# Turning every subtile of the first layernorm on TensorE, and adding up the keys on GpSimd

**Trace summary.** How to read it: one execution, slowest core, us unless ns; L and a number is a source line. 1 busy time by engine, 2 the same in 40 slices (tenths; PEclk the granted TensorE clock), 3 DMA queues, 4 the chain that set the end, 5 groups by cost and what they waited for, 6 DMA issues and landing times.

```text
span 1576.4 us, 19289 instructions; the slowest of 8 cores (1561.8 to 1576.4 us)
## 1 busy us (share of the span) xinstructions
PE 1512.9 (96%) x7080; PEld 689.4 (44%) x7080; DVE 612.0 (39%) x943; ACT 461.6 (29%) x693; POOL 10.9 (1%) x24
## 2 busy tenths in 40 slices
PE   6988849999999999999999999999999999999999
PEld 4433314444444444444444444444444444444444
DVE  6776227557767788878820110110100101101101
ACT  3666200154455444434022032031140130220320
POOL 0000000000000000000000000000000000000000
PEclk9999879999999999999999999999999999999999
DMA  9399570275645454779631111111201201200101
GB/s 294 112 248 232 124 140 1 75 166 151 158 134 160 144 151 112 177 157 222 121 107 34 41 61 40 46 48 48 87 0 54 80 15 46 74 7 36 64 14 40
DMA packets 131514, 158.59 MB, mean 101 GB/s; under 512 B 94048, under 2 KB 94048, under 8 KB 128352
## 3 DMA queue, kind: packets, MB, share of 16 engines
q1 hardware_dynamic: 128544, 132.20, 29.1%
q0 software_dynamic: 2880, 25.17, 9.0%
HBM read 109.12 MB, written 50.33 MB: 101 GB/s over the span
## 4 chain that ended last, share of the span: by engine, by line
PE 83%; DMA 7%; DVE 5%; issue 2%; SPq 1%; ACT 1%; DVEq 0%; ACTq 0%; POOLq 0%
PE psum L382 28%; PE psum L374 25%; PE psum L249 13%; PE psum L471 5%; PE psum L315 4%; PE psum L292 3%; DMA ln<-ln_tm 3%; DMA w<-w1t 2%; SPq L1062 1%; DMA bv_b<-cst_bc 1%; DVE w L1002 1%; PE psum L363 1%; DVE bn L727 1%; PE psum L355 1%; PE psum L346 1%
## 5 line engine op out<-in xcount | busy, mean ns | idle before, releaser
L382 PE MATMUL psum<-w,h_sb 128*128 128x512 bf16 x2048 | 443.3, 379 | 1.3 <-DVE w L1002 1.3
L374 PE MATMUL psum<-l3c,w 128*128 128x512 bf16 x2048 | 443.7, 379 | 0.3 <-ACT h_sb L668 0.3
L668 ACT ACTIVATE h_sb<-psum,cf 128x512 bf16<-128x512 f32 x256 | 175.2, 687 | 651.4 <-PE psum L374 651.4
L382 PEld LDWEIGHTS psum<-w,h_sb 128*128 128x128 bf16 x2048 | 200.3, 98 | 243.2 <-issue 1.8
L374 PEld LDWEIGHTS psum<-l3c,w 128*128 128x128 bf16 x2048 | 200.3, 98 | 242.2 <-issue 0.8
L1020 DVE TENSOR_TENSOR outc<-psum,x_sb 128x512 f32<-128x512 f32 x64 | 43.9, 691 | 645.3 <-PE psum L382 644.8
L315 PE MATMUL psum<-keys,ln_tm 128*128 128x512 bf16 x512 | 114.5, 386 | 23.2 <-DVE gt L818 23.2
L292 PE MATMUL psum<-wk_sb,ln 128*128 128x512 bf16 x448 | 105.8, 400 | 18.8 <-DMA ln<-ln_tm 17.1
L249 PE MATMUL psum<-ln,wu_sb 128*128 128x512 bf16 x512 | 118.7, 379 | 0.0
L471 PE MATMUL psum<-wo_sb,prod 128*128 128x512 bf16 x512 | 116.5, 379 | 2.2 <-ACT ub L627 1.4
L249 PE MATMUL psum<-ln,wq_sb 128*128 128x512 bf16 x512 | 113.1, 379 | 0.0
(11 more groups left out here) (89 smaller groups left out, 787.1 us busy)
## 6 DMA issues: line engine op xcount, KB each, us to landing
x_sb<-x_d SPq DMA_DIRECT2D x8, 2048.0 KB, 8.8
out<-outc SPq DMA_DIRECT2D x64, 256.0 KB, 2.0
xa<-x SPq DMA_DIRECT2D x6, 2048.0 KB, 10.8
ln_d<-ln_tm SPq DMA_DIRECT2D x8, 1024.0 KB, 13.0
xr<-x SPq DMA_DIRECT2D x4, 2048.0 KB, 11.9
x_sb<-x SPq DMA_DIRECT2D x4, 2048.0 KB, 13.9
w<-w1t POOLq DMA_DIRECT2D x8, 1024.0 KB, 9.7
x_d<-xr SPq DMA_DIRECT2D x4, 2048.0 KB, 9.4
```

Source lines behind the costliest of these rows:

```text
L374: mm = e.matmul(b, w[:, k * 512 + (jc % 4) * 128:k * 512 + (jc % 4 + 1) * 128], ch(l3c[t % 2], k), start=(k == 0), stop=(k == 7), skip_gro ...
L382: return e.matmul(bank(b), h_sb[:, jc * T + u * 128:jc * T + (u + 1) * 128], w2_sb[jc // 4][:, (jc % 4) * D + hf * 512:(jc % 4) * D + (hf ...
L668: e.activation(h_sb[:, jc * T:(jc + 1) * T], bank(bank_of[("h", t, jc)]), AF.Gelu, bias=b1s[:, jc:jc + 1]).then_inc(a_h, 1)
```

**Starting point.**

| | before |
|---|---|
| time, median of 3 | 1576.76 us |
| the profiled execution: time | 1578.64 us |
| its span (slowest core, core 6) | 1576.4 us |
| spans of the 8 cores | 1561.8 to 1576.4 us |
| busy, share of span: TensorE, VectorE, ScalarE, GpSimd | 96%, 39%, 29%, 1% |

**Reference program.**

```python
def layer(x):                                # x [8, 4096, 1024] f32, D = 1024
    a = layernorm(x)                         # eps 1e-5, no weights
    q = relu(heads(a @ Wq + bq)); k = relu(heads(a @ Wk + bk))   # 16 heads of 64
    v = heads(a @ Wv + bv);       u = a @ Wu + bu
    kv = einsum('bhnd,bhne->bhde', k, v)     # a sum over all 4096 rows
    kv = clip(abs(kv), 0.01, 100) * sign(kv)
    o = merge(einsum('bhnd,bhde->bhne', q, kv))
    o = layernorm(o) * ln_w + ln_b
    x = x + ((u * o) @ Wo + bo)
    return x + ffn(layernorm(x))             # 1024 -> 4096 -> 1024, weights with low-rank terms
```

**Modification.** TensorE turns all 32 subtiles. The turn of subtile u + 1 stands between the two key halves of subtile u, and ScalarE copies the turned subtile out of PSUM after the two small activations for the reciprocal deviation (`rstd1`) and before relu and the normalisation. The transposing DMAs of tiles 2 to 7 go. VectorE's statistics for a later subtile move from ahead of the first half's eviction to behind it. GpSimd adds each subtile's keys to a f32 sum `ks` and casts it once at the end; it also splits bv, which is loaded early into a place of its own. VectorE's reductions go. In the first 60 us the first subtile of tile 1 is loaded ahead of the last quarter of Wk, and its statistics, turn and relu stand in another order. The declarations of tiles and semaphores are left out here.

```diff
@@ -253,9 +250,14 @@
         def turned(t, u):
 
             n = 4 * t + u
-            e.wait_ge(v_ln, n + 1)
+            if t < 2:
+                e.wait_ge(v_ln, n + 1)
+            else:
+                e.wait_ge(a_ln, n - 7)
             if n >= 2:
                 e.wait_ge(a_tr, 2 * n - 2)
+            if n in (8, 9):
+                e.wait_ge(a_g, 2 * n - 2)
             for k in range(8):
                 b = (0 if n % 2 else 6) + k // 4
                 mm = e.matmul(bank(b, (k % 4) * 128, 128),
...
@@ -282,10 +284,7 @@
         def key_chunk(t, u):
 
             n = keyed(t, u) - 2
-            if t == 1:
-                e.wait_ge(a_tr, 2 * (4 + u) + 2)
-            else:
-                e.wait_ge(d_tr[t % 2][u], 16 * (t // 2))
+            e.wait_ge(a_tr, 2 * (4 * t + u) + 2)
             for hf in (0, 1):
                 e.wait_ge(v_k, n + hf - 3)
                 for k in range(8):
@@ -294,14 +293,20 @@
                                   wk_sb[:, k * D + hf * 512:k * D + (hf + 1) * 512],
                                   start=(k == 0), stop=(k == 7), skip_group_check=True)
                 mm.then_inc(p_k, 1)
+                if hf == 0 and u < 3:
+                    turned(t, u + 1)
+                elif hf == 0 and 2 <= t < 7:
+                    turned(t + 1, 0)
 
...
@@ -400,14 +406,13 @@
         for qd in range(1, 4):
             for u in range(4):
                 key_quarter(u, qd)
-        turned(1, 0)
-        turned(1, 1)
+                if qd == 3 and u == 1:
+                    turned(1, 0)
         for u in range(4):
             key_chunk(1, u)
-            if u < 2:
-                turned(1, u + 2)
         for i in range(8):
             gram(0, i)
+        turned(2, 0)
         for t in range(2, NT):
             for u in range(4):
                 key_chunk(t, u)
...
@@ -557,18 +564,18 @@
         turned(0, 3)
         cast_w(1)
         cast_w(2)
+        rstd1(4)
         cast_w(3)
-        rstd1(4)
+        turned(1, 0)
         rstd1(5)
-        turned(1, 0)
         relu_k(0, 0)
-        relu_k(0, 1)
         turned(1, 1)
         rstd1(6)
+        relu_k(0, 1)
         relu_k(0, 2)
-        relu_k(0, 3)
         turned(1, 2)
         rstd1(7)
+        relu_k(0, 3)
         relu_k(1, 0)
         turned(1, 3)
         relu_k(1, 1)
@@ -578,13 +585,15 @@
             rstd1(8 + i)
             evict_g(i)
             norm1(8 + i)
-        for t in range(2, NT):
-            for u in range(4):
-                if t < 6:
-                    rstd1(4 * t + 8 + u)
-                relu_k(t, u)
-                if t < 6:
-                    norm1(4 * t + 8 + u)
+        turned(2, 0)
+        for c in range(24):
+            if 3 <= c < 19:
+                rstd1(13 + c)
+            if c < 23:
+                turned(2 + (c + 1) // 4, (c + 1) % 4)
+            relu_k(2 + c // 4, c % 4)
+            if 3 <= c < 19:
+                norm1(13 + c)
 
...
-        def sum_rest(c):
-            if c == 0:
-                e.wait_ge(a_k, 32)
-            e.wait_ge(v_ks, 8 + max(c - 1, 0))
-            e.reduce_sum(ksr[c % 2][:], held(0, 6)[:, c * 128:(c + 1) * 128, :],
-                         axis=mybir.AxisListType.X).then_inc(v_kt, 1)
-            e.wait_ge(v_kt, 8 + c + 1)
-            e.tensor_add(ksb[:, c * 128:(c + 1) * 128], ksr[c % 2][:],
-                         ks1[:, c * 128:(c + 1) * 128]).then_inc(v_ks, 1)
 
...
+        evict_half(1, 2, 1)
+        sums1(2, 1)
+        evict_half(1, 3, 0)
+        evict_half(1, 3, 1)
         for i in range(8):
-            sums1(2 + i // 4, i % 4)
-            sum_first(i)
             shift1(2 + i // 4, i % 4)
-        for t in range(2, NT):
-            for u in range(4):
-                if t < 6:
-                    sums1(t + 2, u)
-                evict_half(t, u, 0)
-                if t < 6:
-                    shift1(t + 2, u)
-                evict_half(t, u, 1)
-        e.wait_ge(d_bv, 16)
-        e.tensor_copy(bvh[:], bv_b[:]).then_inc(v_bv, 1)
-        e.wait_ge(v_bv, 1)
-        e.tensor_sub(bvl[:], bv_b[:], bvh[:]).then_inc(v_bv, 1)
-        e.wait_ge(v_bv, 2)
+            if i < 6:
+                sums1(2 + (i + 2) // 4, (i + 2) % 4)
+        for c in range(24):
+            evict_half(2 + c // 4, c % 4, 0)
+            if 3 <= c < 19:
+                sums1(4 + (c - 3) // 4, (c - 3) % 4)
+            evict_half(2 + c // 4, c % 4, 1)
+            if 3 <= c < 19:
+                shift1(4 + (c - 3) // 4, (c - 3) % 4)
         for i in range(8):
-            sum_rest(i)
             evict_g(i)
 
...
@@ -1035,11 +1017,14 @@
         load_x(0, 2)
         load_x(0, 3)
         e.dma_start(out=bk_b[:], in_=bc_d[:, 0:1024]).then_inc(d_bk, 16)
-        for qd in range(1, 4):
-            load_k(qd)
-        for u in range(4):
+        load_k(1)
+        load_k(2)
+        load_x(1, 0)
+        load_k(3)
+        for u in range(1, 4):
             load_x(1, u)
         e.dma_start(out=cf[:], in_=cf_d).then_inc(d_cst, 16)
...
             e.dma_start(out=rows(ln1_d[t]), in_=rows_sb(ln_tm[slot(t)])).then_inc(d_ls[t % 2], 16)
-            if t >= 2:
-                for u in range(4):
-                    e.wait_ge(p_k, keyed(t - 2, u))
-                    e.dma_start(out=chunks(ln1[t % 2])[:, :, u * 128:(u + 1) * 128],
-                                in_=sub(ln_tm[slot(t)], u), transpose=True
-                                ).then_inc(d_tr[t % 2][u], 16)
         e.wait_ge(p_k, keyed(6, 3))
         e.wait_ge(d_ls[0], 64)
         e.dma_start(out=chunks(ln1[0]), in_=ln1_d[0], transpose=True).then_inc(d_l1[0], 16)
         e.wait_ge(p_k, keyed(7, 3))
         e.wait_ge(d_ls[1], 64)
         e.dma_start(out=chunks(ln1[1]), in_=ln1_d[1], transpose=True).then_inc(d_l1[1], 16)
-        e.wait_ge(v_k, 72)
-        e.dma_start(out=bv_b[:], in_=bc_d[:, 1024:2048]).then_inc(d_bv, 16)
         e.wait_ge(p_g, 16)
-        e.wait_ge(v_ks, 16)
+        e.wait_ge(g_ks, 32)
         e.dma_start(out=bo_b[:], in_=bc_d[:, 2048:3072]).then_inc(d_bo, 16)
         e.dma_start(out=rows_sb(xr[0]), in_=rows(x_d[0])).then_inc(d_xr[0], 16)
         e.dma_start(out=rows_sb(xr[1]), in_=rows(x_d[1])).then_inc(d_xr[1], 16)
@@ -1117,11 +1094,32 @@
 
 
     def pool(e):
+        e.wait_ge(d_bv, 16)
+        e.tensor_copy(bvh[:], bv_b[:]).then_inc(g_bv, 1)
+        e.wait_ge(g_bv, 1)
+        e.tensor_sub(bvl[:], bv_b[:], bvh[:]).then_inc(g_bv, 1)
+
+        def key_sum(n):
+            key = sub(k_tm[slot(n // 4)], n % 4)
+            e.wait_ge(a_k, n + 1)
+            if n == 0:
+                e.tensor_copy(ks[:], key).then_inc(g_ks, 1)
+            else:
+                e.wait_ge(g_ks, n)
+                e.tensor_add(ks[:], ks[:], key).then_inc(g_ks, 1)
+
+        for n in range(20):
+            key_sum(n)
         e.wait_ge(a_ln, 20)
         e.dma_start(out=wq_sb[:], in_=wq_d).then_inc(d_w["wq"], 16)
+        for n in range(20, 32):
+            key_sum(n)
         e.wait_ge(d_w["wq"], 16)
         e.wait_ge(p_k, 72)
         e.dma_start(out=wv_sb[:], in_=wv_d).then_inc(d_w["wv"], 16)
+        e.wait_ge(v_k, 72)
+        e.wait_ge(g_ks, 32)
+        e.tensor_copy(ksb[:], ks[:]).then_inc(g_ksb, 1)
         e.wait_ge(d_w["wv"], 16)
         e.wait_ge(a_ln, 24)
         e.dma_start(out=wu_sb[:], in_=wu_d).then_inc(d_w["wu"], 16)
```

More of the change, by code:

```diff
@@ L119, in build_nc @@
     gp = [at("gp%d" % i, 1024, F32, o) for i, o in enumerate(gpo)]
-    gt = [at("gt%d" % i, 1024, BF16, o) for i, o in enumerate([E2O + 6 * KB] + gpo[:7])]
+    gt = [at("gt%d" % i, 1024, BF16, o) for i, o in enumerate([E2O + 2 * KB] + gpo[:7])]
     sgn = at("sgn", 512, F32, E1O + 2 * KB)
@@ L123, in build_nc @@
     bk_b = at("bk_b", 1024, F32, E2O)
-    bv_b = at("bv_b", 1024, F32, E2O)
+    bv_b = at("bv_b", 1024, F32, E1O + 4 * KB)
     ksb = at("ksb", 1024, BF16, E2O)
-    kst = [at("kst%d" % i, 128, F32, SO + 512 * i) for i in range(2)]
-    ksr = [at("ksr%d" % i, 128, F32, E2O + 2 * KB + 512 * i) for i in range(2)]
-    ks1 = at("ks1", 1024, BF16, E2O + 4 * KB)
+    ks = at("ks", 1024, F32, E2O + 4 * KB)
     bvh = at("bvh", 1024, BF16, SO)
@@ L195, in build_nc @@
     d_w = {n: sem("d_" + n) for n in ("wq", "wu", "wo", "wv")}
-    d_tr = [[sem("d_tr%d%d" % (i, u)) for u in range(4)] for i in range(2)]
     d_ls = [sem("d_ls%d" % i) for i in range(2)]
@@ L214, in build_nc @@
     v_nb, a_ln = sem("v_nb"), sem("a_ln")
-    p_k, v_k, a_k, p_g, a_g, v_g, v_bv, v_kt, v_ks = [
-        sem(n) for n in ("p_k", "v_k", "a_k", "p_g", "a_g", "v_g", "v_bv", "v_kt", "v_ks")]
+    p_k, v_k, a_k, p_g, a_g, v_g, g_bv, g_ks, g_ksb = [
+        sem(n) for n in ("p_k", "v_k", "a_k", "p_g", "a_g", "v_g", "g_bv", "g_ks", "g_ksb")]
     p_kk, a_kv, v_kvc = [sem(n) for n in ("p_kk", "a_kv", "v_kvc")]
@@ L302, in gram @@
                 e.wait_ge(a_tr, 16)
+            elif n < 8:
+                e.wait_ge(a_g, 2 * n - 2)
             elif n < 10:
-                e.wait_ge(a_g, 2 * n - 2)
```

(68 more changed lines are left out.)

**Effect.** Run time went up by 1.1%.

| | before | changed |
|---|---|---|
| time, median of 20 runs each | 1578.63 us | 1593.6 us |
| ratio to before, 95% interval | | 1.011 (1.0081 to 1.0139) |
| the profiled execution: time, span | 1578.64, 1576.4 us | 1593.74, 1592.2 us |
| spans of the 8 cores in it | 1561.8 to 1576.4 us | 1575.7 to 1592.2 us |
| median core of an execution, median over the executions | 1569.4 us | 1579.8 us |

The last three rows are worked out from the spans of the cores: for before over the 44 executions that ran beside the experiments, for the changed kernel over the 19 that stand here.

What follows compares the result with a forecast made beforehand. TensorE was taken to bound the kernel. The terms +29 - 2 - 23 - 3 us, and about 3 us less for the first 60 us and core differences, came to about -2 us: 1575 us predicted, range 1553 to 1594 us.

Steps and rivals of the forecast that it cites:

- The wait of the second gram goes: Second gram: TensorE's 23.2 us wait for the first chunk's eviction goes, and about 3 us of half-speed clock behind it.
- A loop makes the key stage longer: Keys of tiles 2 to 7: 16 of 24 subtiles take 6.2 us, the others 4.2; stage 133 us, 29 us longer.
- the clock as a rival: Key loop: TensorE, with gaps, gets a lower clock; 8.0 us for each of 16 subtiles, about 1604 us; slower side's chance 0.08.
- The key stage starts 2 us earlier, since the DMA wait ahead of tile 2 goes: Start of the keys of tiles 2 to 7: about 2 us earlier, without the DMA wait ahead of tile 2.
- The balance of a longer key stage (+29), its earlier start (-2) and the second gram (-23 and -3), +1 us: Key stage and second gram: the forecast's terms +29 - 2 - 23 - 3 us, before the last 3 us less.
- Some 3 us less from the first 60 us and from smaller differences between the cores: First 60 us, and smaller differences between the cores without the transposing DMAs: about 3 us less together.
- GpSimd off the path: Key sums on GpSimd: some 6 us available for each sum, so expected off the path.

**Why the prediction was wrong.**

The prediction was 1575 us, a change of about -2 us; the measured one was +15 us (1593.6 against 1578.63 us, ratio 1.011, interval 1.0081 to 1.0139).

**The main cause of the measured outcome** is a loop through three engines that the change wrote into the key stage of tiles 2 to 7: first key half (512 of the 1024 columns of a subtile's keys) on TensorE, its eviction and then the statistics of a later subtile on VectorE, two small activations and then the copies of the next turned subtile on ScalarE, next first half. Sixteen subtiles took 6.48 us each, and TensorE waited 33.0 us for the copies. With nothing changed but the statistics put back ahead of the eviction, the period fell to 4.4 us, TensorE's wait to 9.8 us, the median core from 1579.8 to 1547.2 us, and the kernel ran at 0.984 (0.9781 to 0.9899) of the time of before. The turns on TensorE, the copies and GpSimd's additions were all still in it, so the order is what cost, not the work.

What the prediction missed is less than that, as it had counted the loop at 29 us. Two terms of its sum failed: the one that took the cores to end closer together, where single late cores cost about 9 us instead, and the size of the loop, 6.48 us a turn for 6.2, about 4.5 us over the 16 turns.

Point by point:

- *The wait of the second gram goes.* Right. It is gone on every core, and the gram's matmuls run at 379 ns on the mean. With this part of the change alone (bv early, sums on GpSimd) the median core gained 20.8 us and the kernel ran at 0.9845 (0.9796 to 0.9894).
- *A loop makes the key stage longer.* Right in kind, and read from the order of instructions and the durations of the trace before. Its price was too low: 6.2 us forecast, 6.48 measured, because only turns at the full clock take 6.08 us. TensorE stood still for some 2 us in each turn, the granted clock fell to 0.80 and 0.77 on the mean of some turns, and a first half of eight matmuls then took 3.3 instead of 1.89 us; with the loop opened it waited 0.4 us a turn on the mean, the clock stayed at 1.00 from 100 to 175 us, and every first half took 1.89 us. The prediction had named the clock as a rival at 8.0 us a turn; in part it came. The stage took 137.5 us on the slowest core where 133 us were forecast, as 16 times 0.28 us are 4.5 us.
- *The key stage starts 2 us earlier, since the DMA wait ahead of tile 2 goes.* Half right. It starts 3.3 us earlier on the mean of the cores, but that comes from the first 60 us: the first gram starts at 51.4 to 54.6 us instead of 56.0 to 57.7. The DMA wait of 2.4 to 4.5 us ahead of tile 2 turned into a wait of 3.12 us for the copies of the first turned subtile.
- *The balance of a longer key stage (+29), its earlier start (-2) and the second gram (-23 and -3), +1 us.* Behind the second gram, at the matmuls that add the bias term, the latest core of before stood at 308.79 us and the latest of the change at 314.32 us: +5.5 us. The gram gave what was forecast, 26 us; the key stage began 4.5 us earlier on that core instead of 2 and was 36 us longer instead of 29; on the core that ended last it was 34 us longer. The gain in the sum was the slowest core's, whose wait was 23.2 us; over the eight cores that wait was 14.8 to 23.2 us, 19.4 on the mean, and every core pays the loop in full. So the mean of the cores stood 10.2 us later at that place, and the median core ended 10.4 us later.
- *Some 3 us less from the first 60 us and from smaller differences between the cores.* The second half of this step failed most. Up to the bias matmuls the cores did stand closer, within 6.5 us (307.8 to 314.3) instead of 14.6 us (294.2 to 308.8). But then single cores ended 12 to 24 us behind the median core, in 11 of 19 executions against 4 of 44 before: in the profiled one a 1 MB block of W2, the second weights of the feed-forward part, took 36 us instead of about 10 beside a transposing load, and two cores took 11 to 12 us more than the others from the bias matmuls to the end. With the two transposing loads of that stretch made plain no core was late in ten executions, and the kernel took 1584.5 us (ratio 1.0033, interval 1.0005 to 1.0061); the four executions of the changed kernel in which no core was over 5 us behind took 1583.7 to 1584.7 us. So I estimate that about 6 us of the 15 are the loop less the gains, and about 9 us (1593.6 less 1584.5) are late cores.
- *GpSimd off the path.* Right: 2.13 us for each sum against a period of 6.48 us.

What makes a core late is not settled. In the nine executions of which a trace is kept, four of 72 cores had a W2 block that took 35.7 to 42.9 us, and these four ended 7 to 23 us behind the median core; the longest on any other core was 28.2 us. Holding back the transposing load of tile 2 did not help (42.9 us for a block on one core, a late core in 4 of 7 executions). Plain loads instead of both transposing ones left 0 of 10 executions with a late core; but the kernel with the loop opened, shifted to the same place in time by 32 us of idle matmuls and with both loads as they were, had only 2 of 11 on that same chip. Side by side on another chip the changed kernel had 2 of 5 and that one 3 of 11. With the loop opened and nothing shifted it was 1 of 3. So late cores need neither the loop nor tile 2's load. The kernel before had a core over 12 us behind in 4 of 44 executions, but no trace shows whether a W2 block was late there too. Whether the transposing loads, the chip or the traffic of other cores sets how often they come, no run here shows.

**What to carry to other kernels.**

When two kinds of work share an in-order engine, follow one item round: if the step behind an eviction feeds, through another engine's queue, the copy that lets the next matmul begin, the period is the sum of all durations round the loop, however idle each engine looks (here TensorE 72% busy, VectorE 45%, ScalarE 55% from 104 to 204 us). Work for a later item belongs ahead of the eviction in such a queue, so that it is done while the matmul runs. And a gain that is a wait for transfers differs from core to core: take it from the median core, and see separately what sets the slowest.

**What the runs showed of the hardware.**

- TensorE stood still for about 2 us in each turn of the loop, and its granted clock went to and fro between its levels of 2.4 and 1.2 GHz: 8 matmuls of 128 x 512 took 1.89 us in one turn and 3.27 us in the next. In the kernel with the loop opened every turn took them in 1.89 us. The Trainium skill, "TensorE: Matmul & The Clock Gate", section "A second HAM failure mode: psum-queue depth-cycling", tells of the same swinging when TensorE idles shortly between groups of matmuls; this trace agrees.
- GpSimd adds a bf16 chunk of 128 x 1024 to a f32 sum in 2.12 us. It slowed two kinds of VectorE's instructions visibly. The timelines of GpSimd and of VectorE, core 1 of the changed kernel:

```profile
42.79 16.02 POOL L1109 TENSOR_TENSOR ks<-ks,keys 128x1024 f32<-128x1024 f32 x7 [3.11 <-ACT keys L532]
```

```profile
45.45 2.29 DVE L762 TENSOR_SCALAR ln_tm<-xa,mv,rst 128x1024 bf16<-128x1024 f32 x1 [0.20 <-ACT rst L519]
47.66 0.68 DVE L793 TENSOR_TENSOR keys<-psum,bk_b 128x512 bf16<-128x512 f32 x1
```

  The normalisation, which takes 0.81 us elsewhere, took 2.29 us beside the additions, while the eviction from PSUM behind it took its usual 0.68 us. The small product of 128 x 1 elements (`nbt`), 0.16 us on the median, took 1.18 us once at 188.38 us, beside additions too; in the kernel before, where GpSimd adds nothing, none took more than 0.16 us. The Trainium skill, "SBUF — State Buffer", section "Who interferes with whom", says that a `tensor_scalar` in a two-port mode and a GpSimd instruction take a shared pair of ports in turn, each for its whole length, and that VectorE's instructions outside these modes with at most one input in SBUF don't. The trace agrees: the eviction has one input in SBUF and one in PSUM. In which mode the normalisation ran, no run here shows.
- With a transposing load and a W2 block under way, one core fell to 38 GB/s from 760 to 765 us, with its DMA engines busy (share 1.26). From 755 to 765 us another late core moved 37 GB/s, and the six others 127 to 237 GB/s.
